# A softmax's last sums taken by column, its reciprocal moved ahead of another step, and three dummy products, in the wide attention stage of an eight-core kernel

## Chip, cores, metric

One Trainium2 chip (trn2), all eight cores, two dies of four (cores 0 to 3 and 4 to 7). Each core runs the same program on its own sequence. The metric is the device time of the slowest core in microseconds (us), lower is better.

## What is computed

Eight layers on `x` of shape (8, 512, 128), one sequence of 512 rows for each core, with LN the layer norm without weights:

```
x = x + patch_attention(LN(x))     # patches of 128 rows, 16 heads of 8
x = x + product_key_ffn(LN(x))
x = x + wide_attention(LN(x))      # the stage that changes
x = x + product_key_ffn(LN(x))
x = x + attention(LN(x)); x = x + linear_ffn(LN(x)); x = x + attention(LN(x)); x = x + linear_ffn(LN(x))
```

The stage that changes, cut to what matters:

```
def _L0_attn_b_ref(x, kernel, WO):        # x: 512 x 128, h = 16 heads, d = 64
    q, k, v = (einsum('bsm,hmd->bhsd', x, kernel[n]) for n in range(3))
    scores = einsum('bhsd,bhtd->bhst', q, k) * (1.0 / (d * d * h))
    attn = softmax(scores, axis=-1)
    out = einsum('bhst,bhtd->bhsd', attn, v)
    out = transpose(out, (0, 2, 3, 1)).reshape(b, s, d * h)
    return einsum('bsf,fm->bsm', out, WO[0])
```

## The kernel before, in words

The engines are TensorE (PE, the matrix products), VectorE (DVE), ScalarE (ACT), GpSimd (POOL) and SyncE (SP, which issues DMAs). Each stage writes out by hand what each engine does, in its order, and semaphores are all that ties the engines together. An engine runs its instructions in the order in which they are issued, so one that waits holds all behind it. `x` stays in SBUF as 128 partitions x 4 tiles x 128.

The wide attention takes the 16 heads in 8 pairs; a pair's two heads (h = 0, 1) lie on the upper and the lower 64 rows or columns of the array and run side by side. For each pair:

- `projection` (L1652): q and k, 64 x 512 for each head, three products of the split operands; ACT copies the first part (`first_part`, L1507), DVE takes what is left (`second_part`, L1547, "`q_b`", "`k_b`").
- `scores_for_max` (L1665), four tiles t: the scores with a query in each partition, 128 x 1024 for both heads; DVE reduces them to the row maxima (`maxima`, L1552). When the four are there, PE transposes them (`turn_maxima`, L1671), DVE copies them to a row (`max_row`, L1560) and SP's DMA puts it into `max_rows` (L1466).
- `scores_for_exp` (L1689), four tiles kt: the transposed scores less the maximum, four pairs of instructions; ACT takes the exponential (`exponential`, L1520) into `probs`, with keys in the partitions and the 512 queries along the free axis.
- `weigh_values` (L1706): `probs` times v into a bank of 128 x 512; POOL adds the four tiles of `probs` (`add_exponentials`, L1493 and L1496), and `add_sums` (L1720) multiplies that sum with a 128 x 64 matrix of ones, so that each query's sum stands in all 64 rows of its head. DVE inverts the sums (`invert_sums`, L1568) in two halves of 256 columns and multiplies (`normalise`, L1574).
- `project_out` (L1744): the normed pair times the output weights, summed over the pairs in the two banks `ps_y`; after the last one DVE adds the result to `x` (`add_out`, L1580), which releases the next stage.

The loop has 8 steps of 4 units. Step s does the scores for the exponential of pair s, the scores for the maximum of pair s + 1 (and tile 0 of s + 2), the values of pair s - 1 and, in units 0 and 1, the projections of pair s + 2. In every unit PE's order is: scores for the exponential, scores for the maximum, values; then in unit 2 the transpose of the maxima, in unit 1 the sums of pair s - 1, then projections, values of v (`values`, L1637) in some unit 3s, and in steps 6 and 7 the output projections of earlier pairs. DVE's order in a unit is: the maximum; in units 0 and 1 the second part of q or k; in unit 2 `max_row`; in units 1 and 2 a half of the reciprocals; in unit 3 the normalisation.

The last pair has no sums by POOL beyond its first two tiles: `add_last_sums` (L1733) adds three parts with the ones matrix on PE, four instructions each; then DVE goes through four tiles, each a reciprocal of 128 x 128, a product of 128 x 128, and PE's output projection of that tile behind it.

Products of 32-bit floats (f32) come as two instructions each, those of the split type (fp32r) as one.

The lead-in, ahead of the loop: PE transposes the normed `x` (L1753), waits until DVE has split it (`xb_done`), projects q and k of pairs 0 and 1 between the four scores for the maximum of pair 0 and two `values`, transposes the maxima of pair 0, does `scores_for_max(1, 0)`, and the loop's first scores wait for the DMA of the maxima. `keep_clock_up` (L732) puts products of the identity on a bank that is not read, two of them ahead of the transposes; each product is a 128 x 128 by 128 x 512 one in f32, so two instructions:

```
for n in range(products):
    pe.matmul(bank, ident[:], ident[:].unsqueeze(1).to_broadcast([P, TILES, P]), start=True, stop=True)
```

In `matmul(out, a, b)` a is loaded as weights and b streams through.

## Time and profile before

| what | value |
|---|---|
| median of three runs | 487.84 us (485.6 to 490.13) |
| the profiled execution's own time | 487.89 us |
| its span, slowest core (core 6) | 486.1 us |
| spans of the eight cores | 479.1 to 486.1 us |
| PE, DVE, ACT, POOL busy on core 6 | 425.3, 297.8, 222.4, 89.5 us |

The span goes from a core's first to its last instruction; the time holds 1.8 us more. Start times are from the span's start. The page is that of core 6, and the groups below are of core 6 where they name no other. PE's matmuls overlap, so a row's duration runs beyond the start of the next row. PEld is PE's weight load. The granted clock is the share of TensorE's full speed that the chip allowed in a stretch: 1.00 is 2.4 GHz and 0.50 is 1.2 GHz. "Idle before" in brackets is the time in which the engine stood, and what released it.

### The profile page before, as it was taken

To read this page: it belongs to the slowest core of one execution; us is meant where nothing else is said; L and a number is where in the kernel's file an instruction comes from. 1 tells how busy PE (TensorE), PEld (TensorE's weight loads), DVE (VectorE), ACT (ScalarE), POOL (GpSimd) and SP (SyncE) were. 2 spreads that over 40 slices of the span, in tenths; PEclk is the share of its full clock that TensorE was granted. 3 is DMA by queue.
4 is the path that set the end of the run, shared out by engine and by line. 5 is a ranking of instruction groups with operands and counts; after the bars stand their busy time and mean duration, and the time that the engine had idled before them with its cause. 6 is when DMAs were issued, how large, how long until landed. Compare 5 with 4: busy or idle time off the path is not lost.

```text
span 486.1 us, 6191 instructions; the slowest of 8 cores (479.1 to 486.1 us)
## 1 busy us (share of the span) xinstructions
PE 425.3 (87%) x2194; PEld 230.4 (47%) x2194; DVE 297.8 (61%) x676; ACT 222.4 (46%) x416; POOL 89.5 (18%) x91
## 2 busy tenths in 40 slices
PE   6688698996788998898997978999999869999984
PEld 3465435993453444344543358854433245443332
DVE  3551379666657556646436896758897054889803
ACT  2354358443353433342220593355777415577740
POOL 3800100004065444445421000010000021000001
PEclk8755997887788888888997979995599997559998
DMA  4510340000000000000002100000000000000000
GB/s 102 103 20 3 72 102 0 2 1 0 0 2 0 0 2 1 2 0 2 0 1 56 20 1 1 1 0 1 3 1 2 1 1 0 1 2 3 1 1 22
DMA packets 14382, 6.50 MB, mean 13 GB/s; under 512 B 9008, under 2 KB 13744, under 8 KB 14352
## 3 DMA queue, kind: packets, MB, share of 16 engines
q1 hardware_dynamic: 13680, 4.66, 4.3%
q0 software_dynamic: 672, 1.45, 1.5%
q8 instruction: 18, 0.29, 0.2%
q14 instruction: 12, 0.10, 0.1%
HBM read 5.71 MB, written 0.26 MB: 12 GB/s over the span
## 4 chain that ended last, share of the span: by engine, by line
PE 68%; DVE 17%; ACT 5%; issue 5%; DMA 2%; POOL 1%; DVEq 0%; ACTq 0%; SPq 0%; POOLq 0%
PE banks L597 11%; PE banks L1689 7%; PE banks L664 7%; PE banks L1706 6%; PE banks L1143 4%; PE banks L545 4%; PE banks L1652 3%; DVE wide_rowmax L1552 3%; PE banks L1154 3%; DVE ffn_pair L943 2%; PE banks L673 2%; PE banks L640 2%; PE banks L604 2%; DVE ffn_top L1023 2%; PE banks L1665 2%
## 5 line engine op out<-in xcount | busy, mean ns | idle before, releaser
L464 DVE TENSOR_REDUCE attn_rowmax<-banks 128x1 f32<-128x512 f32 x128 | 81.4, 681 | 16.1 <-PE banks L597 15.7
L409 ACT ACTIVATE attn_probs<-banks 128x512 f32<-128x512 f32 x128 | 67.8, 602 | 25.2 <-PE banks L604 25.0
L597 PE MATMUL banks<-attn_k_rows,attn_q_rows 64*128 64x512 f32 x128 | 63.6, 583 | 0.4 <-DVE attn_rowmax L464 0.4
L764 POOL TENSOR_TENSOR norm_rstd<-norm_var_eps,power 128x4 f32<-128x4 f32 x8 | 9.1, 1140 | 292.8 <-DVE norm_var_eps L757 292.8
L604 PE MATMUL banks<-attn_q_rows,attn_k_rows 64*128 64x512 f32 x128 | 59.5, 544 | 0.9 <-ACT attn_probs L409 0.9
L1520 ACT ACTIVATE wide_probs<-banks 128x512 f32<-128x512 f32 x64 | 34.7, 595 | 53.1 <-PE banks L1689 53.1
L1552 DVE TENSOR_REDUCE wide_rowmax<-banks 128x2 f32<-128x1024 f32 x32 | 38.5, 1203 | 19.8 <-PE banks L1665 19.7
L597 PEld LDWEIGHTS banks<-attn_k_rows,attn_q_rows 64*128 64x128 f32 x128 | 26.8, 240 | 34.6 <-issue 23.8
L1496 POOL TENSOR_TENSOR wide_part_sums<-wide_part_sums,wide_probs 128x512 f32<-128x512 f32 x28 | 35.0, 1270 | 26.0 <-ACT wide_probs L1520 26.0
L1706 PE MATMUL banks<-wide_probs,wide_v 128*64 128x512 f32 x128 | 37.9, 681 | 0.0
L1568 DVE RECIPROCAL wide_rsum<-banks 128x256 f32<-128x256 f32 (+1 forms) x18 | 28.1, 1564 | 10.9 <-PE banks L1720 8.2
L664 PE MATMUL banks<-attn_probs,spread_v_one 128*32 128x512 f32 x256 | 34.5, 629 | 0.0
L604 PEld LDWEIGHTS banks<-attn_q_rows,attn_k_rows 64*128 64x128 f32 x128 | 25.1, 220 | 8.4 <-issue 5.0
L1493 POOL TENSOR_TENSOR wide_part_sums<-wide_probs 128x512 f32<-128x512 f32 x16 | 20.0, 1270 | 43.5 <-ACT wide_probs L1520 43.5
L1143 PE MATMUL banks<-ffn_diag,ffn_gate 128*128 128x128 f32 x192 | 25.0, 292 | 0.0
L1143 PEld LDWEIGHTS banks<-ffn_diag,ffn_gate 128*128 128x128 f32 x192 | 24.2, 207 | 0.1
L988 ACT ACTIVATE ffn_gate<-ffn_pair,ffn_neg_best 128x512 f32<-128x512 f32 x32 | 20.4, 707 | 7.6 <-PE banks L1148 7.6
L1048 DVE SCALAR_TENSOR_TENSOR ffn_gate<-ffn_pair,ffn_best,ffn_gate 128x512 f32<-128x512 f32 x32 | 21.9, 741 | 0.0
L732 PE MATMUL banks<-ident 128*128 128x512 f32 x30 | 18.7, 746 | 3.7 <-POOL ident L1821 1.5
L1689 PE MATMUL banks<-wide_q_a,wide_k_a 64*128 64x512 f32 x64 | 17.5, 542 | 1.1 <-DMA wide_max_rows<-wide_maxT 1.1
L943 DVE TENSOR_TENSOR ffn_pair<-ffn_sim 128x2048 f32<-128x2048 f32 x8 | 18.3, 2283 | 0.0
L460 DVE TENSOR_REDUCE patch_rowmax<-banks 128x4 f32<-128x512 f32 x16 | 10.8, 681 | 9.6 <-PE banks L596 9.6
(249 smaller groups left out, 715.4 us busy)
## 6 DMA issues: line engine op xcount, KB each, us to landing
wide_w_q_whole<-in_L_attn_b_kernel_dram SPq DMA_DIRECT2D x1, 512.0 KB, 4.9
wide_w_k_whole<-in_L_attn_b_kernel_dram SPq DMA_DIRECT2D x1, 512.0 KB, 6.5
wide_w_v_whole<-in_L_attn_b_kernel_dram SPq DMA_DIRECT2D x1, 512.0 KB, 7.9
wide_w_wo<-in_L_attn_b_WO_dram SPq DMA_DIRECT2D x2, 256.0 KB, 6.2
lin_w_w<-in_L_ffn_W_dram SPq DMA_DIRECT2D x2, 256.0 KB, 3.0
attn_q_rows<-attn_maxT SPq DMA_DIRECT2D x32, 2.0 KB
x<-in_L_attn_a_x_dram SPq DMA_DIRECT2D x1, 256.0 KB, 2.6
ffn_w_wq<-in_L_ffn_Wq_dram SPq DMA_DIRECT2D x1, 256.0 KB, 4.4
```

The lines of the kernel that those rows point to most:

```text
L409: act.activation(probs[:, slot, first:first + SEQ], ps_exp[(UNITS * step + unit) % 3], ACT.Exp, scale=D ** -0.5).then_inc(exp_done, 1)
L464: dve.tensor_reduce(rowmax[:, step % 2, u:u + 1], bank, AX.X, ALU.max).then_inc(max_done, 1)
L597: return pe.matmul(bank, q[:, tile(unit)], k, start=True, stop=True)
L604: return pe.matmul(bank, k[:, tile(unit)], q, start=True, stop=True)
L664: last = pe.matmul(pv_banks[group][32 * j:32 * (j + 1), :], lhs, probs[:, slot, SEQ * kt:SEQ * (kt + 1)], start=(kt == 0), stop=(kt == TIL ...
L1143: pe.matmul(ps_gate[b][:, P * c:P * (c + 1)], gate[:, b, h, P * c:P * (c + 1)], diag[:, b, h, :], start=(h == 0 and c == 0), stop=False)
L1496: last = pool.tensor_tensor(part, part, p[:, kt, :], ALU.add)
L1520: act.activation(probs[:, pair % 2, h, kt, :], ps_exp[h], ACT.Exp, scale=SCALE).then_inc(exp_done, 1)
L1552: dve.tensor_reduce(rowmax[:, pair % 2, :, t], ps_max.rearrange("p (h k) -> p h k", h=2), AX.X, ALU.max).then_inc(max_done, 1)
L1568: dve.reciprocal(rsum[:, columns], bank[:, columns]).then_inc(rsum_done, tiles.stop - tiles.start)
L1689: last = pe.matmul(ps_exp[h], left, right, start=(n == 0), stop=(n == 3))
L1706: last = pe.matmul(pv_bank(pair)[rows(h), :], v[:, kt, D * head:D * (head + 1)], probs[:, pair % 2, h, kt, :], start=(kt == 0), stop=(kt = ...
```

## The change

It has three parts, all in the wide attention.

- In the loop, `add_sums` goes from unit 1 to unit 0, and on DVE `invert_sums` goes ahead of `second_part`.
- The last pair: the sums are taken by column. Each of 24 products has a 128 x 128 tile of the probabilities as its weights and one column of ones as what streams, and adds into one of 8 columns (tile and head) of `ps_last_sums`. DVE inverts the 128 x 8 block once. `spread_last` turns each column into 64 equal rows by a product of the broadcast column with the identity, for two tiles at a time; ACT copies each half to `rsum`, DVE multiplies each half of 256 columns, and `project_out` follows in halves. The two additions to `x` come last.
- The lead-in has three more `keep_clock_up` of one product: behind the transposes, ahead of the transpose of pair 0's maxima (with a wait for the first copied v), and behind `scores_for_max(1, 0)`.

```diff
--- before.py
+++ after.py
@@ -1388,6 +1388,7 @@
         probs = s.sb("probs", [P, 2, 2, TILES, SEQ])
         part_sums = s.sb("part_sums", [P, 2, 2, SEQ])
         rsum = s.sb("rsum", [P, SEQ])
+        rsum_last = s.sb("rsum_last", [P, 2 * TILES])
         normed = s.sb("normed", [P, PAIRS, SEQ])
 
         ps_max = program.banks[:, 0:2 * SEQ]
@@ -1398,6 +1399,7 @@
         ps_sums = s.ps()
 
         ps_y = (ps_proj["q"], ps_proj["k"])
+        ps_spread = (ps_sums, ps_exp[0])
         ps_turned = ps_heads_max[0]
         ps_last_pv, ps_last_sums = ps_heads_max
         first_banks = {("q", 0): ps_exp[0], ("k", 0): ps_exp[1], ("q", 1): ps_proj["k"], ("k", 1): ps_pv}
...
@@ -1539,6 +1544,12 @@
                         first_part("qk"[u], step + 2)
                     if value_at(step, u) is not None:
                         copy_v(value_at(step, u))
+            for half in range(2):
+                act.wait_ge(spread_full, half + 1)
+                if half == 0:
+                    act.wait_ge(normed_done, TILES * LAST)
+                act.activation(rsum[:, 2 * P * half:2 * P * (half + 1)], ps_spread[half][:, 0:2 * P], ACT.Copy)\
+                    .then_inc(spread_done, 1)
 
         @s.vector
         def _(dve):
@@ -1560,18 +1571,17 @@
                 dve.tensor_copy(maxT[:, pair % 2, :], ps_turned[0:2 * TILES, 0:P]).then_inc(maxT_done, 1)
 
             def invert_sums(pair, tiles):
-                bank = ps_last_sums if pair == LAST else ps_sums
                 columns = slice(P * tiles.start, P * tiles.stop)
                 dve.wait_ge(sums_full, pair + 1)
                 if pair:
                     dve.wait_ge(normed_done, TILES * pair)
-                dve.reciprocal(rsum[:, columns], bank[:, columns]).then_inc(rsum_done, tiles.stop - tiles.start)
+                dve.reciprocal(rsum[:, columns], ps_sums[:, columns]).then_inc(rsum_done, tiles.stop - tiles.start)
 
             def normalise(pair, tiles):
                 columns = slice(P * tiles.start, P * tiles.stop)
                 dve.wait_ge(pv_full, pair + 1)
                 dve.wait_ge(rsum_done, TILES * pair + tiles.stop)
-                dve.tensor_tensor(normed[:, pair, columns], pv_bank(pair)[:, columns], rsum[:, columns], ALU.mult)\
+                dve.tensor_tensor(normed[:, pair, columns], ps_pv[:, columns], rsum[:, columns], ALU.mult)\
                     .then_inc(normed_done, tiles.stop - tiles.start)
 
             def add_out(half):
@@ -1606,20 +1616,24 @@
                 for u in range(TILES):
                     if max_unit_at(step, u) is not None:
                         maxima(*max_unit_at(step, u))
-                    if u < 2 and step + 2 < PAIRS:
-                        second_part("qk"[u], step + 2)
                     if u == 2 and step + 1 < PAIRS:
                         max_row(step + 1)
                     if u in (1, 2) and step:
                         invert_sums(step - 1, slice(2 * (u - 1), 2 * u))
+                    if u < 2 and step + 2 < PAIRS:
+                        second_part("qk"[u], step + 2)
                     if u == 3 and step:
                         normalise(step - 1, slice(0, TILES))
-            for t in range(TILES):
-                invert_sums(LAST, slice(t, t + 1))
-                normalise(LAST, slice(t, t + 1))
-                if t == 2:
-                    add_out(0)
-            add_out(1)
+            dve.wait_ge(sums_full, PAIRS)
+            dve.reciprocal(rsum_last[:], ps_last_sums[:, 0:2 * TILES]).then_inc(rsum_last_done, 1)
+            for half in range(2):
+                columns = slice(2 * P * half, 2 * P * (half + 1))
+                dve.wait_ge(pv_full, PAIRS)
+                dve.wait_ge(spread_done, half + 1)
+                dve.tensor_tensor(normed[:, LAST, columns], ps_last_pv[:, columns], rsum[:, columns], ALU.mult)\
+                    .then_inc(normed_done, 2)
+            for half in range(2):
+                add_out(half)
 
         @s.tensor
         def _(pe):
@@ -1730,9 +1744,26 @@
                     pe.wait_ge(exp_done, 2 * (TILES * LAST + n + 2))
                 for h in range(2):
                     source = part_sums[:, LAST % 2, h, :] if n == 0 else probs[:, LAST % 2, h, n + 1, :]
-                    last = pe.matmul(ps_last_sums[rows(h), :], ones[:], source, start=(n == 0), stop=(n == 2))
+                    for t in range(TILES):
+                        column = 2 * t + h
+                        last = pe.matmul(ps_last_sums[:, column:column + 1], source[:, tile(t)], ones[:, 0:1],
+                                         start=(n == 0 and column == 0), stop=(n == 2 and column == 2 * TILES - 1))
                 if n == 2:
                     last.then_inc(sums_full, 1)
+
+            def spread_last(half):
+
+                if half == 0:
+                    pe.wait_ge(rsum_last_done, 1)
+                    pe.wait_ge(rsum_done, TILES * LAST)
+                    pe.wait_ge(exp_done, 2 * TILES * PAIRS)
+                for t in range(2):
+                    for h in range(2):
+                        column = 2 * (2 * half + t) + h
+                        last = pe.matmul(ps_spread[half][rows(h), tile(t)],
+                                         rsum_last[:, column:column + 1].to_broadcast([P, D]), ident[:],
+                                         start=True, stop=True)
+                last.then_inc(spread_full, 1)
 
             def project_out(pair, tiles):
                 if pair == 0:
@@ -1740,7 +1771,7 @@
                     pe.wait_ge(b_done["k"], PAIRS)
                     pe.wait_ge(v_done, 2 * FIRST_V)
                 for t in tiles:
-                    pe.wait_ge(normed_done, TILES * pair + (t + 1 if pair == LAST else TILES))
+                    pe.wait_ge(normed_done, TILES * pair + (2 * (t // 2 + 1) if pair == LAST else TILES))
                     last = pe.matmul(ps_y[t // 2][:, tile(t % 2)], normed[:, pair, tile(t)], wo[:, pair, :],
                                      start=(pair == 0 and t % 2 == 0),
                                      stop=(pair == LAST and t % 2 == 1))
@@ -1752,6 +1783,7 @@
                 pe.wait_ge(xn_done, t + 1)
                 last = pe.transpose(ps_proj["q"][:, tile(t)], xn[:, t, :], ident[:])
             last.then_inc(xnT_full, 1)
+            keep_clock_up(pe, ps_pv, ident, 1)
             pe.wait_ge(xb_done, 1)
             pe.wait_ge(w_b_done, 1)
             projection("q", 0)
@@ -1766,8 +1798,11 @@
             values(0)
             scores_for_max(0, 3)
             values(1)
+            pe.wait_ge(v_done, 1)
+            keep_clock_up(pe, ps_sums, ident, 1)
             turn_maxima(0)
             scores_for_max(1, 0)
+            keep_clock_up(pe, ps_sums, ident, 1)
             pe.wait_ge(minus_set, 4)
 
             for step in range(PAIRS):
@@ -1781,7 +1816,7 @@
                         turn_maxima(step + 1)
                     if step == LAST and u:
                         weigh_values(LAST, u - 1)
-                    if u == 1 and step:
+                    if u == 0 and step:
                         add_sums(step - 1)
                     if step == LAST and u == 3:
                         add_last_sums(0)
@@ -1796,6 +1831,8 @@
                         project_out(4 + u, range(TILES))
             add_last_sums(2)
             weigh_values(LAST, 3)
+            spread_last(0)
+            spread_last(1)
             project_out(PAIRS - 2, range(TILES))
             project_out(LAST, range(TILES))
 
```

## Rows read from the trace of the kernel before

**Rows 1.** The page, part 4: shares of the chain that ended last, by engine.

```profile
PE 68%; DVE 17%; ACT 5%; issue 5%; DMA 2%; POOL 1%; DVEq 0%; ACTq 0%; SPq 0%; POOLq 0%
```

**Rows 2.** Spans and mean granted clock of the cores, three of eight.

```profile
...
core 0: 484.5 us, clock 0.856
...
core 5: 479.4 us, clock 0.858
core 6: 486.1 us, clock 0.827
```

**Rows 3.** Windows, core 6: busy us (count) by engine, then granted clock, DMA share, GB/s.

```profile
...
24.00:48.00 24.00, 20.64 (x226) 14.63 (x226) 8.75 (x20) 11.27 (x21) 0.46 (x1) 0.50 0.07 13
114.50:117.50 3.00, 2.93 (x6) 1.83 (x6) 0.64 (x1) 0.60 (x1) 0.00 (x0) 0.50 0.00 0
128.30:131.30 3.00, 3.00 (x12) 2.12 (x13) 1.06 (x2) 1.09 (x2) 0.00 (x0) 0.50 0.00 0
157.70:174.50 16.80, 15.38 (x71) 6.95 (x70) 10.22 (x11) 6.13 (x11) 7.54 (x7) 0.81 0.00 0
227.40:250.00 22.60, 22.29 (x136) 11.67 (x135) 10.21 (x8) 6.51 (x12) 10.01 (x8) 1.00 0.00 1
```

**Rows 4.** Windows, core 0: a drop, a period with one, a period without.

```profile
...
154.30:157.00 2.70, 2.70 (x9) 0.55 (x6) 2.14 (x3) 1.09 (x2) 1.81 (x2) 0.50 0.01 2
169.70:186.30 16.60, 14.81 (x70) 6.43 (x71) 10.29 (x10) 6.14 (x11) 7.46 (x7) 0.90 0.00 1
186.30:201.40 15.10, 13.30 (x71) 6.08 (x71) 10.19 (x10) 6.14 (x11) 7.53 (x7) 1.00 0.01 2
```

**Rows 5.** Timeline, PE of core 6: start us, us, instruction, [idle before].

```profile
...
150.73 0.43 PE L1665 MATMUL banks<-wide_k_a,wide_q_a 64*128 64x512 f32 x2
151.09 1.28 PE L1706 MATMUL banks<-wide_probs,wide_v 128*64 128x512 f32 x4
153.79 0.29 PE L1671 MATMUL banks<-ident,wide_rowmax 128*8 128x128 f32 x1 [1.42 <-DVE wide_rowmax L1552]
```

**Rows 6.** Waits of core 6, 128 to 262 us: us in total, times, longest.

```profile
...
PE banks L1671 <- DVE wide_rowmax L1552: 8.7, 7, 1.4
```

**Rows 7.** Timeline of DVE, core 6, the same unit.

```profile
...
150.30 0.69 DVE L1547 TENSOR_TENSOR wide_k_b<-banks,wide_k_a 128x512 fp32r<-128x512 f32 x1 [2.67 <-ACT wide_k_a L1507]
150.91 1.75 DVE L1568 RECIPROCAL wide_rsum<-banks 128x256 f32<-128x256 f32 x1
152.57 1.16 DVE L1552 TENSOR_REDUCE wide_rowmax<-banks 128x2 f32<-128x1024 f32 x1
```

**Rows 8.** Timeline of PE, core 0, the same wait at full clock.

```profile
...
153.03 0.27 PE L1671 MATMUL banks<-ident,wide_rowmax 128*8 128x128 f32 x1 [1.79 <-DVE wide_rowmax L1552]
```

**Rows 9.** Timeline of POOL, core 6, the last sums of pair 1.

```profile
...
156.06 2.51 POOL L1496 TENSOR_TENSOR wide_part_sums<-wide_part_sums,wide_probs 128x512 f32<-128x512 f32 x2 [1.97 <-ACT wide_probs L1520]
```

**Rows 10.** Timeline of PE, core 6, lead-in.

```profile
...
108.41 2.36 PE L732 MATMUL banks<-ident 128*128 128x512 f32 x4 [0.47 <-DVE x L1069]
...
114.54 1.65 PE L1652 MATMUL banks<-wide_xnT_part,wide_w_q_parts 128*128 128x512 f32 x3 [1.41 <-DVE wide_xnT_part L1593]
...
125.74 0.30 PE L1671 MATMUL banks<-ident,wide_rowmax 128*8 128x128 f32 x1 [0.32 <-DVE wide_rowmax L1552]
...
128.11 0.77 PE L1689 MATMUL banks<-wide_q_a,wide_k_a 64*128 64x512 f32 x2 [1.06 <-DMA wide_max_rows<-wide_maxT]
```

**Rows 11.** Timeline, core 6, end of the stage.

```profile
...
252.83 1.03 PE L1733 MATMUL banks<-wide_part_sums,wide_ones 128*64 128x512 f32 x4
...
255.62 0.96 DVE L1568 RECIPROCAL wide_rsum<-banks 128x128 f32<-128x128 f32 x1 [2.69 <-PE banks L1733]
...
258.29 0.30 PEld L1744 LDWEIGHTS banks<-wide_w_wo,wide_normed 128*128 128x128 f32 x2 [0.73 <-DVE wide_normed L1574]
...
261.92 0.42 DVE L1580 TENSOR_TENSOR x<-x,banks 128x256 f32<-128x256 f32 x1 [0.83 <-PE banks L1744]
```

**Rows 12.** The chain that ended last, core 6: start us, us, what.

```profile
...
267.14 1.61 PE banks L1118 x2
```

More of the change, by code:

```diff
@@ L1431, in wide_attention @@
         normed_done = s.sem("normed_done")
+        rsum_last_done = s.sem("rsum_last_done")
+        spread_full = s.sem("spread_full")
+        spread_done = s.sem("spread_done")
         y_full = s.sem("y_full")
```

## Prediction

> **What bounds the kernel now.** I read the page's shares of the chain first: 68% of the span is TensorE (PE) and 17% VectorE (DVE) [rows 1], so an idle microsecond of PE is worth looking for. Then the cores: the slowest is core 6 with 486.1 us, core 0 has 484.5 [rows 2]. The profiled execution took 487.89 us, 1.8 more than that span, and stands on the median of 487.84; the sum below is made for core 6 and against 487.89. Third, the windows, for the clock. Core 6 holds a granted clock of 0.81 in the wide stage's main loop and 1.00 from about 227 us, with three us at 0.50 (the lower level, 1.2 GHz) at 114.5 and again at 128.3 [rows 3]. Core 0 runs the same loop at 1.00 (2.4 GHz), but falls to 0.50 for about 2.7 us after most of its waits: a step's period is 16.6 us with such a drop and 15.1 without [rows 4].
>
> What a step waits for shows in the timeline of PE. In its unit 2 PE finishes the values' products (start 151.09, 1.28 long, so 152.37) and stands 1.42 us until the transpose of the row maxima can start at 153.79 [rows 5]. The seven such waits of the loop are 8.7 us [rows 6]: five of 1.42 (steps 1 to 5), one of 1.3 in step 0 and one of 0.3 in step 6. DVE's timeline says why: the row maximum of this unit starts at 152.57, directly behind a reciprocal of 1.75 us that began at 150.91, behind `k_b` [rows 7], while its scores were there from 151.2 (L1665, 150.73 and 0.43 long [rows 5]). On core 0 the same wait is 1.79 us [rows 8], as its PE is faster.
>
> **The change, part by part.**
>
> *Sums one unit earlier, reciprocal ahead of the second part.* The four instructions of L1720 move from unit 1 to unit 0, so DVE can take the reciprocal right behind unit 1's maximum, in the 2.67 us in which it now waits for `k_a` [rows 7]. Unit 1 is shorter by the four sums, some 1.0 us (as four of the same kind in the tail, below), so that hole shrinks to 1.6. The reciprocal takes 1.66 (150.91 to the maximum's start at 152.57), so it fills the hole and `k_b` starts on time or 0.05 later. `k_b` ends at 150.9 by the present clock of events, and the maximum is wanted at 151.2: 0.3 us to spare. The queue moved past is just `k_b`, whose reader is a step away. So the maximum starts at 151.20 instead of 152.57, and the transpose at 152.5 instead of 153.79, 0.1 behind PE's own work. Gain on core 6: 5 x (1.42 - 0.1) = **6.6 us**. Steps 0 and 6 have no reciprocal in front and gain nothing. What is late next is PE itself. What the moved sums wait for: POOL's last add of the pair runs 156.06 to 158.57 [rows 9], and PE would ask at 160.5, behind unit 0's values' products; with the shorter wait both move, and 1.9 us stay. Were that cover gone, each us late would cost a us per step. On core 0 PE's unit is about 0.6 us shorter, so `k_b` ends some 0.4 us too late, and with the 0.3 us that DVE's reduction outlasts the values' products there, about 0.7 of the 1.79 us stays. But most drops should go as well: even 1.8 us of standing isn't always followed by one (the period of 15.1, [rows 4]). Then core 0 gains 5 x 1.1 plus four drops of 1.5, some 11.5 us, and is no longer close to being slowest.
>
> *Three dummy products in the lead-in.* One is half of the 2.36 us that four instructions take [rows 10], 1.0 to 1.2 us at 0.81, twice at half clock. The first stands in the 1.41 us in which PE waits for `xnT_part`, 114.54 [rows 10]: it is covered. The second stands before the transpose of pair 0's maxima, where PE is idle for 0.32 us only [rows 10]: the transpose, and the DMA of its row behind it, come 1.1 - 0.3 = **0.8 us later**. The third stands where PE waits 1.06 us for that DMA [rows 10]: it just covers itself, with 0.1 to spare or too much. What they can bring is the clock: behind the two gaps PE has 3.0 us at 0.50 where 0.81 is around it [rows 3], and each such stretch costs up to 3.0 x (1 - 0.50/0.81) = 1.15 us. I take 1.1 each, as PE ends nearly all waits there. Sum of this part: 0.8 - 1.1 - 1.1 = **-1.4 us**; from both sides +0.9 (no clock won) and -2.2 (and the second hidden).
>
> *The last pair's sums by column.* Away go twelve instructions of L1733, 252.83 to 255.41, 2.6 us, and DVE's chain of four reciprocals of 0.96 and products, which now ends the stage at 262.34 [rows 11]. In come 24 products, 48 instructions, each with a weight load of 128 columns and one moving column. The trace has none such. Two weight loads of this size with nothing ahead of them last 0.30 us with 0.19 for the last, so they follow at 0.11 us [rows 11]: 48 x 0.11 = 5.3 us. Ends for this: 48 x 0.055 = 2.6 if only half of a load shows (the 64-column form), 48 x 0.22 = 10.6 at half clock throughout. I take 0.11, which is the same kind of load. They are all on PE's path, since PE has no idle there. Then, from 252.83: sums to 258.1; four instructions of values' products, 1.0 as L1733's four, 259.1 (the reciprocal of 8 columns is hidden under it); two spreads of 8 instructions, pairs on different columns of the array, 0.55 each by the same 0.11 for a pair with some start, 260.2; the eight of pair 6, 8 x 0.13 = 1.1, 261.3 (ScalarE's two copies and DVE's two products of some 0.4 us each run beside them, without them the last products would wait 1.7 us); the eight of pair 7, 1.0, 262.3; result and last addition (0.42, [rows 11]) 262.8. Against 262.34 that is **+0.5 us**: the DVE chain was replaced by PE work of the same length.
>
> And this PE work is thin. Core 6 shows a clock of 0.50 from 24 to 48 us with PE busy for 20.64 of 24 us, with products that use few rows or columns [rows 3]. One-column products are thinner yet, 5.3 us of them. I take it that the clock falls to 0.50 among them and is back before the stage ends, over some 5 us of PE work: **+2.5 us**. It gives back about 0.7 in the next stage, whose first projection now runs at half speed, 1.61 us for two instructions at 267.14 [rows 12]. This part: +0.5 + 2.5 - 0.7 = **+2.3 us**. From both sides: -1.5 (cheap loads) to +5.
>
> **Sum.** -6.6 - 1.4 + 2.3 = -5.7: core 6 goes from 486.1 to 480.4, and the time to **482.2 us**. Other stages are untouched. Core 0 and those like it come to about 475, if their clock stays.
>
> A rule of the Trainium skill speaks against counting on that. Only cores 6 and 7 hold 0.81 in the loop here, and core 0 holds 1.00 [rows 3, 4]. The skill ("TensorE: Matmul & The Clock Gate", Part 1: The HAM clock gate) says that a peak-current limiter takes a whole die to 13/16 of the clock once three of its cores run dense products. The trace agrees with the level, 0.81, but not with the whole die: core 5, of core 6's die, has a mean of 0.858 as core 0 has 0.856, against core 6's 0.827 [rows 2]. Were it to take the whole chip in the loop, that is part of R4 below.
>
> **The rivals.** *R1, the clock doesn't fall in the new tail.* For it: weight loads keep PE busy all the time. Against: the stretch at 24 us [rows 3]. Time: 482.2 - 2.5 + 0.7 = 480.4. *R2, the dummies cost only.* The clock falls anyway behind the gaps; for it, core 6's clock falls with no visible rule of where, and transposes remain between. Time: 482.2 + 2.2 = 484.4. *R3, no core is at 0.81 in the runs.* Then the slowest is one like core 0: 484.5 - 11.5 + 0.9 = 474, with 1.8 some 476. For it: it is a matter of the other cores' load. Against: the state lasted for 160 us here. *R4, the other side: the denser loop keeps the clock at 0.81 for longer.* It acts from 227 us, where core 6 now has 1.00 [rows 3]: up to the end of the next stage at 315 us there are 88 us, 68% of them PE's [rows 1], and each of these is up to 0.23 longer, say 0.15: +9, so 491. It decides from the point where 0.81 lasts 35 us longer on the slowest core, which cancels half of the gain; on more cores but no longer, it changes little, since their step at 0.81 without waits is 16.7 - 1.3 = 15.4 us, under the 16.6 that core 0 has now [rows 4]. Against it: steps 6 and 7 are the densest of the loop and ran at 1.00. *R5, the moved sums find POOL late* or DVE's new order makes another wait as long as the old. Then nothing of the 6.6 comes: 488.8. The margins above speak against it.
>
> **How the numbers follow.** The forecast, 482.2 us, gets 0.38; R1 0.22; R2 0.14; R3 0.11; R4 0.09; R5 0.06. About 1% is what a measurement of this kernel tells from no change: below 483.0 is faster, above 492.7 slower. Faster: 0.8 of the forecast's share, all of R1 and R3, a little of R2: 0.66. Slower: half of R4 and a bit of R5, 0.07. The same: 0.27. The range leaves out the far part of R3, R4 and R5: 475.5 to 488.
>
> **What would show it.** In the changed profile, on a core at 0.81: the five waits of L1671 at 0.1 to 0.2 instead of 1.42, and a step's period of 15.4 instead of 16.75; on a core at 1.00: waits of 0.7, no 0.50 within the steps, period near 14. In the lead-in: 0.81 or more at the two gaps, and the transpose's idle gone. In the tail: loads 0.11 apart for 5.3 us, half a clock behind them. The prediction is wrong if PE's idle reappears ahead of the sums or of the scores, or if the 48 instructions are much cheaper or dearer than 5 us.

## The result, and the profile after

The kernel after takes 473.95 us (median of four runs, 473.52 to 476.16), the one before 487.76 beside it (four runs, 485.6 to 490.13): a ratio of 0.9725, interval 0.9671 to 0.9780. The gain is 13.8 us where 5.6 were forecast; 473.95 lies below the range of 475.5 to 488. The profiled execution took 473.52 us. In many executions told of below (nearly all of sessions B and C, with every kernel) some pairs of cores run at a granted clock of 0.81 for fifty microseconds or more, as core 6 did before, and such a pair alone can set a run's time; stretches are therefore compared on cores that hold 1.00 there, unless 0.81 is said.

The spans and mean clocks of the kernel after, three cores of eight [rows 2], and the chain's shares [rows 1]:

```profile
...
core 0: 466.6 us, clock 0.894
...
core 5: 471.7 us, clock 0.870
core 6: 470.3 us, clock 0.881
```

```profile
PE 69%; DVE 17%; issue 5%; ACT 5%; DMA 2%; POOL 2%; DVEq 0%; ACTq 0%; POOLq 0%
```

No core is near the 0.827 of core 6 before, and the shares are the old ones: PE is still most of the chain. Lines have moved; L1685 is the transpose of the maxima (L1671 before), L1720 the values, L1563 the row maximum, L1578 the reciprocal, L1749 the sums by column. The waits of core 5, 120 to 245 us (us in total, times, longest), where core 6 had 8.7 us before [rows 6]:

```profile
...
PE banks L1685 <- DVE wide_rowmax L1563: 3.5, 7, 1.3
```

And the same unit (unit 2 of a step) on core 0, PE first and DVE behind it [rows 5, 7, 8]:

```profile
...
172.78 0.40 PE L1679 MATMUL banks<-wide_k_a,wide_q_a 64*128 64x512 f32 x2
173.10 1.08 PE L1720 MATMUL banks<-wide_probs,wide_v 128*64 128x512 f32 x4
174.55 0.27 PE L1685 MATMUL banks<-ident,wide_rowmax 128*8 128x128 f32 x1 [0.37 <-DVE wide_rowmax L1563]
```

```profile
...
171.07 1.75 DVE L1578 RECIPROCAL wide_rsum<-banks 128x256 f32<-128x256 f32 x1
172.74 0.63 DVE L1558 TENSOR_TENSOR wide_k_b<-banks,wide_k_a 128x512 fp32r<-128x512 f32 x1
173.28 1.21 DVE L1563 TENSOR_REDUCE wide_rowmax<-banks 128x2 f32<-128x1024 f32 x1
```

The reciprocal now stands ahead of `k_b`, and the maximum starts at 173.28, a tenth after its scores are there (172.78 + 0.40). Of the wait of 1.79 us, 0.37 is left.

Windows of core 0: the loop, two of the new tail, and one in the next stage (us, busy us and count of PE, PEld, DVE, ACT, POOL; granted clock, DMA share, GB/s) [rows 4]:

```profile
...
137.00:215.00 78.00, 75.86 (x409) 35.52 (x409) 56.00 (x55) 33.85 (x61) 43.10 (x35) 1.00 0.01 1
...
237.00:239.00 2.00, 2.00 (x14) 2.00 (x14) 0.00 (x0) 0.00 (x0) 0.00 (x0) 0.67 0.00 0
239.00:243.00 4.00, 4.00 (x21) 2.75 (x22) 0.21 (x1) 0.00 (x0) 0.00 (x0) 0.50 0.00 0
...
270.00:273.00 3.00, 3.00 (x16) 3.00 (x15) 2.90 (x11) 3.00 (x8) 0.00 (x0) 0.50 0.00 0
```

The loop holds 1.00 without a drop. The tail loses the clock from 237 us, in the middle of the one-column products, of which the second row here has 32:

```profile
...
233.59 1.95 PE L1749 MATMUL banks<-wide_ones,wide_part_sums 128*128 128x1 f32 x16
235.40 4.89 PE L1749 MATMUL banks<-wide_ones,wide_probs 128*128 128x1 f32 x32
240.22 1.97 PE L1720 MATMUL banks<-wide_probs,wide_v 128*64 128x512 f32 x4
```

The first sixteen follow at 1.81 / 16 = 0.113 us, at 1.00. The 32 take 4.82, and behind them the values' products, 1.0 us for four elsewhere, take 1.8 at 0.50.

With the old tail the clock falls too, near its end. It is seen in `e4`, the changed kernel with the tail of before (below), whose last addition ends at 245.0 us on core 0:

```profile
...
240.00:243.00 3.00, 1.26 (x7) 0.69 (x5) 2.79 (x6) 0.00 (x0) 0.00 (x0) 1.00 0.00 0
243.00:245.00 2.00, 0.80 (x2) 0.50 (x2) 0.94 (x4) 0.00 (x0) 0.00 (x0) 0.51 0.00 0
```

But there PE mostly stands and DVE's chain is what ends last [rows 11], so half a clock costs little. In the new tail the fall comes earlier, and PE works through all of it.

To see where the time went, each core's span is cut at starts of rows of PE's and DVE's timelines: *ahead* up to the first `wide_xn`, *lead* from there to pair 0's transpose of the maxima, *step 0* from there to pair 1's, *loop* to pair 7's, *tail* to the end of the last addition to `x`, *next* the FFN behind it (to the first normed tile of the stage after it), *rest* to the end. Means in us; of before, cores 0 to 5, which hold 1.00 in the loop; of after, all eight:

| | ahead | lead | step 0 | loop | tail | next | rest | span |
|---|---|---|---|---|---|---|---|---|
| before | 110.6 | 15.7 | 11.4 | 94.7 | 27.9 | 50.9 | 170.8 | 481.9 |
| after | 110.8 | 14.0 | 9.8 | 81.5 | 31.6 | 52.3 | 169.5 | 469.5 |
| difference | +0.2 | -1.7 | -1.6 | -13.2 | +3.7 | +1.4 | -1.3 | -12.4 |

The slowest full-clock core before was core 0 with 484.5, the slowest core now has 471.7: 12.8 us less. Core 6, at 486.1, stood only 1.6 above core 0; with it the 14.4 us of the profiled executions are complete.

### The profile page after: what moved, and what is told of

The parts are those of the page before. It is cut to its first block, busy times and chain, and to the rows that moved or that the text cites. A ratio compares the mean times of both kernels' runs of the same rounds, so it can differ in the third digit from the quotient of the medians.

```text
span 471.7 us, 6300 instructions; the slowest of 8 cores (466.6 to 471.7 us)
## 1 busy us (share of the span) xinstructions
PE 417.3 (88%) x2252; PEld 230.0 (49%) x2252; DVE 293.7 (62%) x671; ACT 223.5 (47%) x418; POOL 89.9 (19%) x91
## 4 chain that ended last, share of the span: by engine, by line
PE 69%; DVE 17%; issue 5%; ACT 5%; DMA 2%; POOL 2%; DVEq 0%; ACTq 0%; POOLq 0%
PE banks L597 11%; PE banks L664 7%; PE banks L1703 7%; PE banks L1720 5%; PE banks L1143 4%; PE banks L545 4%; DVE wide_rowmax L1563 3%; PE banks L1154 2%; PE banks L673 2%; DVE wide_rsum L1578 2%; PE banks L640 2%; PE banks L604 2%; DVE ffn_pair L943 2%; DVE ffn_top L1023 2%; PE banks L1775 2%
## 5 line engine op out<-in xcount | busy, mean ns | idle before, releaser
L464 DVE TENSOR_REDUCE attn_rowmax<-banks 128x1 f32<-128x512 f32 x128 | 81.4, 681 | 16.1 <-PE banks L597 15.7
L1563 DVE TENSOR_REDUCE wide_rowmax<-banks 128x2 f32<-128x1024 f32 x32 | 38.8, 1212 | 14.4 <-PE banks L1679 14.1
L1720 PE MATMUL banks<-wide_probs,wide_v 128*64 128x512 f32 x128 | 34.8, 630 | 0.0
L1578 DVE RECIPROCAL wide_rsum<-banks 128x256 f32<-128x256 f32 x14 | 24.3, 1739 | 3.4 <-PE banks L1734 3.4
L732 PE MATMUL banks<-ident 128*128 128x512 f32 x36 | 20.7, 691 | 3.7 <-POOL ident L1858 1.5
L477 DVE RECIPROCAL attn_rsum<-banks 128x16 f32<-128x16 f32 x8 | 2.0, 246 | 23.3 <-PE banks L673 23.3
```

What stands on the lines that cost most here:

```text
L464: dve.tensor_reduce(rowmax[:, step % 2, u:u + 1], bank, AX.X, ALU.max).then_inc(max_done, 1)
L1563: dve.tensor_reduce(rowmax[:, pair % 2, :, t], ps_max.rearrange("p (h k) -> p h k", h=2), AX.X, ALU.max).then_inc(max_done, 1)
L1578: dve.reciprocal(rsum[:, columns], ps_sums[:, columns]).then_inc(rsum_done, tiles.stop - tiles.start)
L1720: last = pe.matmul(pv_bank(pair)[rows(h), :], v[:, kt, D * head:D * (head + 1)], probs[:, pair % 2, h, kt, :], start=(kt == 0), stop=(kt = ...
```

## The experiments

A session is one chip, with the kernel before run among the others. Session A: `e1` to `e4`, before 488.65 us. Session B: `e5`, `e6`, `e7`, `e9`, before 496.2 us. Session C: `e8`, `e10`, `e11`, `e12`, before 503.08 us. Whole times tell little in B and C, and the stretches are read in their place. The kernel after has whole times only from its own session, so it is compared with the experiments by stretches.

**The three parts, each alone, and the first with the third.** Theory: the loop's gain is that of a full-clock core, the tail costs. Rival: much of the gain comes from the tail or the lead-in.

`e1_loop_alone`:

```diff
 DVE:  if u in (1, 2) and step: invert_sums(...)      # now ahead of second_part
-PE:   if u == 1 and step: add_sums(step - 1)
+PE:   if u == 0 and step: add_sums(step - 1)
```

> The loop's part alone: sums one unit earlier and the reciprocal ahead of the second part; tail and lead-in as before. Theory A (the slowest core runs its loop at full clock, and the gain is the five shorter waits plus the clock drops that went with them): 5 x 1.4 + 4 x 1.5, some 13 us, ratio 0.973 or below; waits of L1671 at 0.37, period 13.7 us. Theory B (the gain is the waits alone, as on a core at 0.81): 6.6 us, ratio 0.986, and drops to 0.50 remain in the steps. Theory C (much of the 13.8 us comes from the lead-in and the tail): under 5 us, ratio above 0.99.

Measured: 471.59 us, ratio 0.9650 (0.9607 to 0.9692). Loop 81.5 on all cores, the rest of the stage as before (lead 15.7, step 0 11.4, tail 28.0). Of the 17.1 us 13.2 are in the loop; *rest*, which no edit touches, is 3.0 shorter.

`e2_tail_alone`: before with the sums by column, `spread_last` and the halves.

> The tail's part alone: the last pair's sums by column; loop and lead-in as before. Theory A (the one-column products are dear and pull the clock down): from the last L1671 to the last addition to x 31.6 us instead of 27.8, so +3.8 less up to 1 us given back in the next stage: +3, ratio 1.006. Theory B (my sum without a fall of the clock): +0.5, ratio 1.001. Theory C (the tail helps, by what follows it): below 0.998.

Measured: 493.51 us, ratio 1.0085 (1.0044 to 1.0125). The cores form two groups. On 0, 1, 2 and 5 the tail is 31.6 and *next* 52.3; on 3, 4, 6 and 7 they are 30.0 and 49.7. Core 0 and core 3, the second part of the column sums:

```profile
...
253.81 4.52 PE L1749 MATMUL banks<-wide_ones,wide_probs 128*128 128x1 f32 x32
```

```profile
...
254.14 3.89 PE L1749 MATMUL banks<-wide_ones,wide_probs 128*128 128x1 f32 x32
```

and their clocks further on, from 256 and from 260 us (both have 0.50 between them):

```profile
...
256.00:258.00 2.00, 2.00 (x14) 2.00 (x13) 0.00 (x0) 0.00 (x0) 0.00 (x0) 0.63 0.00 0
...
260.00:263.00 3.00, 3.00 (x23) 2.65 (x20) 0.85 (x2) 0.77 (x2) 0.00 (x0) 0.50 0.00 0
```

```profile
...
256.00:258.00 2.00, 2.00 (x19) 1.99 (x18) 0.00 (x0) 0.00 (x0) 0.00 (x0) 0.88 0.00 0
...
260.00:263.00 3.00, 3.00 (x31) 2.83 (x28) 0.85 (x2) 0.77 (x2) 0.00 (x0) 0.84 0.00 0
```

The same instructions, but on core 3 the clock falls about 1.0 us later (0.88 and 0.63 as means between 1.00 and 0.50) and is back by 261. By these means it is down for 3.4 us on core 3 and for 6.5 or more on core 0. The tail costs 2.1 us there and 3.7 on core 0, against 27.9: the 1.6 between them are half of the 3.1 us. An estimate from these rows: without any fall the new tail would take some 30.0 - 1.7 = 28.3, 0.4 more than the old one. No run shows it. With *next* it costs 0.9 us on the cores of core 3's group (79.7 against 78.8, before's mean) and 5.1 on the others (83.9). The groups differ already in step 0, ahead of any edit (11.2 in core 3's, 11.5 to 11.6 in core 0's).

`e3_dummies_alone`: the three `keep_clock_up` and the wait for `v_done`, nothing else.

> The three dummy products alone. Theory A (they buy clock in the gaps): from the first norm statistics to the first L1671 1.1 us less and from the loop's first product to the transpose of step 0 1.4 us less on full-clock cores, in sum -2 us, ratio 0.996. Theory B (they cost only): +0.8 us, ratio 1.002, and 0.50 remains behind both gaps.

Measured: 483.61 us, ratio 0.9885 (0.9821 to 0.9948). Lead 12.9 to 14.6 on seven cores (16.6 on core 7), step 0 9.8, loop 93.2 to 94.8, tail 27.7 to 28.0.

`e4_loop_dummies_old_tail`: `e1` and `e3` together.

> The changed kernel with the tail of before. Theory A (the tail costs 3 us net): 3 us faster than the changed kernel, 471 us, ratio to before 0.966. Theory B (the tail is neutral): 474 us, ratio 0.972. Theory C (the thin tail hands the next stage a better clock that is worth more than it costs): slower than the changed kernel.

Measured: 467.91 us, ratio 0.9575 (0.9524 to 0.9626), and spans of 460.4 to 464.5: the best ratio of all. Tail plus *next* is 28.0 + 50.3 = 78.3 where after has 31.6 + 52.3 = 83.9. So the new tail takes back 5.6 us of what the other two bring. The chain of core 0 shows where in *next* (start, us, what); first after, then `e4`:

```profile
...
250.62 1.10 PE banks L1118 x2
...
269.02 6.79 PE banks L1154 x32
```

```profile
...
249.81 1.16 PE banks L1118 x2
...
268.26 3.84 PE banks L1154 x32
```

The first projection (1.61 before on core 6 [rows 12]) isn't the difference; the 32 products of L1154 are, with the clock at 0.50 from 270 to 273 us (window above). On five cores of after L1154 takes 5.2, and the clock falls once more behind it (core 2: 0.57 from 286 to 290 us). In `e2` core 0 has 5.36 there, and core 3 3.84. But the new tail isn't needed for it. The kernel before has it as well: PE's rows of core 0 and of core 1,

```profile
...
283.09 5.47 PE L1154 MATMUL banks<-ffn_w_wd,ffn_mlp_hidden 128*128 128x128 f32 x32 [2.90 <-DVE ffn_mlp_hidden L1074]
```

```profile
...
284.94 3.84 PE L1154 MATMUL banks<-ffn_w_wd,ffn_mlp_hidden 128*128 128x128 f32 x32 [2.90 <-DVE ffn_mlp_hidden L1074]
```

Ahead of L1154 PE stands 2.90 us on both, and in after and `e4` too (2.89 to 2.90). On some cores half a clock follows, on others none; in the profile after all eight are hit, in that of `e4` none.

**Which half of the loop's edit.** Theory: both are needed, as the prediction has it. Rival: one of them alone is enough.

`e5_sums_early_only`: only PE's line of `e1`. `e6_dve_order_only`: only DVE's.

> Only PE's side of the loop's part: the sums in unit 0, DVE's order as before (second part, then reciprocal). Theory A (both are needed: the reciprocal still stands behind the wait for k_a, and so in front of the maximum): the five waits stay at 1.5 to 1.8 us, time within 2 us of before. Theory B (the earlier sums are enough): waits 0.4, the full 17 us of the loop's kernel.

> Only DVE's side: the reciprocal ahead of the second part, the sums still in unit 1. Theory A (the reciprocal now waits for the sums, which end about 1 us later than the maximum of unit 1, and k_b for the reciprocal): the reciprocal starts at about 1.2 us before k_b did, the maximum 0.6 us earlier, waits 1.1 to 1.2 us instead of 1.79, 3 us of waits and perhaps some of the drops: ratio 0.985 to 0.994. Theory B: no gain without the earlier sums, ratio 1.00.

Measured: `e5` 495.9 us and `e6` 487.02 (481.9 to 495.07), both without an interval that tells. By the stretches it is plain: the loop is 94.7 in `e5` and 81.3 in `e6`. `e5` keeps the wait,

```profile
...
153.59 0.27 PE L1671 MATMUL banks<-ident,wide_rowmax 128*8 128x128 f32 x1 [1.77 <-DVE wide_rowmax L1552]
```

and `e6` has it down to 0.33. PE and then DVE of `e6`, core 0:

```profile
...
178.78 0.27 PE L1671 MATMUL banks<-ident,wide_rowmax 128*8 128x128 f32 x1 [0.33 <-DVE wide_rowmax L1552]
```

```profile
...
175.29 1.76 DVE L1568 RECIPROCAL wide_rsum<-banks 128x256 f32<-128x256 f32 x1 [0.70 <-PE banks L1720]
176.97 0.63 DVE L1547 TENSOR_TENSOR wide_k_b<-banks,wide_k_a 128x512 fp32r<-128x512 f32 x1
177.51 1.21 DVE L1552 TENSOR_REDUCE wide_rowmax<-banks 128x2 f32<-128x1024 f32 x1
```

With the sums still in unit 1, DVE waits 0.70 us for them, and the maximum comes no later for it: its scores (start 177.05, 0.40 long) end at 177.45. The rival holds for DVE's half; PE's half of the edit buys nothing. What was expected of `e6` missed as well: waits of 1.1 to 1.2 us, where they are 0.33.

**How much of the loop's gain is the wait, how much the clock.** `e7_waits_filled` keeps before's order and its waits, and fills them in steps 1 to 5 with a product whose result isn't used:

```diff
+                    if u == 2 and 1 <= step < PAIRS - 2:
+                        pe.wait_ge(b_done["k"], step + 3)
+                        keep_clock_up(pe, ps_proj["k"], ident, 1)
                     if u == 2 and step + 1 < PAIRS:
                         turn_maxima(step + 1)
```

> The kernel before with one dummy product of 0.9 us inside each of the five waits, on the bank of k, which is read by then. The maxima come no earlier, so only the clock can change. Theory A (about half of the loop's gain is the clock drops that follow the waits): no 0.50 in steps 1 to 5, the loop from the second L1671 to the last 88.5 us instead of 94.7, ratio 0.987. Theory B (the drops have another cause than the wait in front of them): 94.7 us stay, ratio 1.00.

Measured: 496.22 us, no interval that tells. The loop is 88.6 on all eight cores. PE of core 0, and its windows, `e7` first and before behind it:

```profile
...
151.39 1.08 PE L1706 MATMUL banks<-wide_probs,wide_v 128*64 128x512 f32 x4
152.40 1.12 PE L732 MATMUL banks<-ident 128*128 128x512 f32 x2
154.26 0.27 PE L1671 MATMUL banks<-ident,wide_rowmax 128*8 128x128 f32 x1 [0.74 <-DVE wide_rowmax L1552]
```

```profile
...
142.00:220.00 78.00, 74.15 (x376) 33.02 (x375) 53.08 (x52) 32.30 (x59) 40.10 (x32) 1.00 0.00 1
```

```profile
...
142.00:220.00 78.00, 69.04 (x343) 30.58 (x339) 49.44 (x48) 29.38 (x53) 36.42 (x30) 0.93 0.00 1
```

The maximum comes as late as before (1.12 + 0.74 of dummy and standing, where 1.79 us of standing were), yet the clock stays at 1.00 instead of 0.93. The starts of the transposes on core 0, from pair 1's to pair 7's, are apart (us):

```
before  14.95 16.64 16.63 15.09 16.65 14.65   sum 94.6
e7      14.98 15.10 15.08 15.10 15.08 13.23   sum 88.6
after   13.57 13.68 13.66 13.66 13.66 13.22   sum 81.5
```

Of the 13.2 us, 6.1 are four drops of the clock (three of 1.55 and one of 1.42), and 7.1 are five waits shorter by 1.42 (1.79 - 0.37).

**The tail.** `e8_dense_work_between` is after with full products put between the column sums; theory: they hold the clock. Rival: it falls all the same.

```diff
                         add_last_sums(0)
+                        project_out(PAIRS - 2, range(TILES))
                         add_last_sums(1)
...
-            project_out(PAIRS - 2, range(TILES))
```

> The changed kernel with the output projection of pair 6 (8 instructions, 1.1 us, in both kernels anyway) put between the first and the second third of the sums by column. Theory A (the clock falls because of the row of one-column products, and 1.1 us of full products in it is enough to hold it): no 0.50 in the tail, from the last L1685 to the last addition 28.3 instead of 31.6 us. Theory B (the fall only comes later, since 5.3 us in all stay thin): it starts about 1.1 us later, the tail takes 31 to 31.6 us. Theory C (weight loads alone set the tail): no fall matters, 31.6 stays with loads 0.11 us apart throughout.

Measured: 486.9 us (475.07 to 506.14), no ratio. The tail is 31.7 to 33.4, longer than after's. Core 0, timeline and windows:

```profile
...
236.09 1.14 PE L1775 MATMUL banks<-wide_w_wo,wide_normed 128*128 128x128 f32 x8
237.07 5.55 PE L1749 MATMUL banks<-wide_ones,wide_probs 128*128 128x1 f32 x32
```

```profile
...
235.00:240.00 5.00, 5.00 (x41) 5.00 (x40) 0.00 (x0) 0.00 (x0) 0.00 (x0) 0.85 0.00 0
240.00:245.00 5.00, 5.00 (x25) 3.75 (x26) 0.21 (x1) 0.00 (x0) 0.00 (x0) 0.50 0.00 0
...
268.00:274.00 6.00, 3.58 (x32) 3.58 (x32) 5.86 (x18) 5.99 (x12) 0.00 (x0) 1.00 0.01 3
```

The clock falls at about 238.5 (0.85 as a mean of 1.00 and 0.50), 0.8 us later than in after, where the sums also began 0.7 earlier, and it stays down through 245. The theory falls: 1.1 us of full products did not hold the clock. The tail is longer for a second reason as well: PE now stands ahead of pair 7's projection, where pair 6's was in after,

```profile
...
246.42 1.17 PE L1775 MATMUL banks<-wide_w_wo,wide_normed 128*128 128x128 f32 x8 [0.59 <-DVE wide_normed L1633]
```

so the run doesn't say what full products in that place are worth by themselves. *Next* is 49.7 on three cores, without a drop at L1154 (core 0 above), and 51.1 on five, with one (core 2: 0.57 from 272 to 276 us). Tail and *next* together are 82.0 to 84.5, after's 83.9 among them.

`e9_old_tail_sums_first` is `e4` with the last sums ahead of the last two values' products, and DVE's chain in halves: two reciprocals of 256 columns run while PE multiplies.

```diff
-                    if step == LAST and u:
+                    if step == LAST and u in (1, 2):
                         weigh_values(LAST, u - 1)
...
             add_last_sums(2)
+            weigh_values(LAST, 2)
             weigh_values(LAST, 3)
```

> The loop's part and the dummies, with the tail of before put in another order: on PE the values' product of the last pair's tile 2 goes behind the three ones products, and DVE takes two reciprocals of 256 columns first and the products behind them. Theory A (the old tail ends on DVE's chain, which can start 0.9 us earlier and saves single starts): from the last L1671 to the last addition 25.8 instead of 28.0 us, 2.2 us faster than with the tail of before, 466 us. Theory B (PE is as late as DVE there): no difference from it, 468 us.

Measured: 479.17 us, ratio 0.9655 (0.9603 to 0.9707). The tail is 25.8 on every core, 2.2 us under the old one and 5.9 under the new. DVE and PE of core 0:

```profile
...
236.85 3.37 DVE L1568 RECIPROCAL wide_rsum<-banks 128x256 f32<-128x256 f32 x2 [1.88 <-PE banks L1733]
```

```profile
...
236.58 1.89 PE L1706 MATMUL banks<-wide_probs,wide_v 128*64 128x512 f32 x8
238.40 1.16 PE L1744 MATMUL banks<-wide_w_wo,wide_normed 128*128 128x128 f32 x8
240.55 1.16 PE L1744 MATMUL banks<-wide_w_wo,wide_normed 128*128 128x128 f32 x8 [1.00 <-DVE wide_normed L1574]
```

The reciprocals (3.4 us) run beside 2.9 us of products, and PE stands 1.00 us.

**The lead-in, one dummy.** Theory: the first dummy alone restores the clock of the projections, and step 0 stays. Rival: the second one is what shortens the lead-in. `e10_first_dummy_only` is before with the first of the three.

> Only the first of the three dummies, behind the transposes. Theory A (it alone restores the clock of the projections): from the first normed tile to the first L1671 the same 14.0 us as with all three, from 15.7, and from there to the transpose of step 0 still 11.2 to 11.6. Theory B (the second dummy is what shortens the lead-in): 15.7 stays. Either way at most 2 us of time, ratio 0.996 to 1.00.

Measured: 499.23 us, ratio 0.9947 (0.9839 to 1.0055), inconclusive by itself. The stretches on the six full-clock cores: lead 13.5 to 14.3, mean 13.7; step 0 12.4, which was 11.4 and was expected to stay so. The loop's first scores, core 0, behind their wait of 1.11 us for the DMA:

```profile
...
126.95 0.66 PE L1689 MATMUL banks<-wide_q_b,wide_k_a 64*128 64x512 f32 x2
127.37 0.66 PE L1689 MATMUL banks<-wide_q_a,wide_k_b 64*128 64x512 f32 x2
```

They stand 0.42 apart, 0.23 in after: behind the second gap the clock is down. The first dummy alone takes 2.0 off the lead-in and costs 1.0 in step 0, so it brings 1 us of the 3.3.

**A control, and the parts put together.** `e11_before_again` is before, unchanged.

> The kernel of before once more, as a control and for a profile without 0.81 in the loop, if it comes so. Theory A (0.81 is a state that pairs of cores fall into in some executions, whatever the kernel): any pattern of pairs. With all cores at 1.00 the slowest loop is 94.7 us, its wait of L1671 1.79, and the spans differ from the first profile by 2 us or less. Theory B (the kernel before always brings 0.81 to a pair): 0.81 in the loop again.

Measured: 505.81 us (two runs). Cores 6 and 7 hold 1.00 in the loop (94.6), the other six 0.81 (98.3 to 98.7). It is another pattern than the first profile's; and that the kernel before doesn't always bring 0.81 is seen in session A, where no core of its nine executions has a mean under 0.846.

`e12_dve_order_new_tail` is `e9` with PE's sums back in unit 1: DVE's order, the three dummies and the tail of `e9`.

> The best parts together: only DVE's order changed in the loop, the three dummies, and the old tail with its sums first and two reciprocals of 256 columns. Theory A (the parts add up: 13.4 of the loop, 3.1 of the lead-in, 2.2 of the tail): 18 to 22 us under before, ratio 0.957 to 0.963, and 8 us under the changed kernel. Theory B (with the lead-in's better clock the loop falls back somewhere): loop over 82 us.

Measured: 490.47 us (479.38 to 491.48), no ratio. Its cores in the profiled execution:

```profile
core 0: 463.1 us, clock 0.886
core 1: 464.2 us, clock 0.880
core 2: 486.6 us, clock 0.790
core 3: 484.2 us, clock 0.796
...
```

Cores 0, 1, 4 and 5 have loop 81.3, tail 25.8 and spans of 463 to 467: the parts add up there, and with the sums in unit 1 the loop is again 0.2 shorter than in `e9` (81.5). Cores 2, 3, 6 and 7, at 0.81, have a loop of 91.9, and in it no wait is shown (core 2):

```profile
...
182.79 0.29 PE L1671 MATMUL banks<-ident,wide_rowmax 128*8 128x128 f32 x1
```

## Why the prediction was wrong in size, point by point

**The failed step is the choice of the core.** The sum was made for core 6, at 0.81, as if a kernel's slowest core were one like it. It was a condition of two cores in one execution. The mean clocks of before in session A bear this out: nine executions of 486.43 to 490.5 us, all cores between 0.846 and 0.872, and spans up to 488.7. None of the four executions of the kernel after has a core with a mean under 0.868. The profile had it too: core 0, at full clock, was 1.6 us short of core 6. What counts is the gain of such a core, and that was the text's second sum. This is R3, held at 0.11, with some 476; it happened, at 473.95. That 476 came so near is in part luck: it has 11.5 + 1.4 - 2.3 = 10.6 us of gain, and its terms measured 13.2 + 3.3 - 5.1 = 11.4, too little gain in two of them against too little cost in the third.

**The loop at 0.81: right.** Forecast: a period of 15.4 instead of 16.75, 6.6 us. Such cores in `e9` and `e12`: 15.44, hence 5 x 1.31 = 6.6. No execution of the kernel after shows a loop at 0.81.

**The loop at 1.00: a size off.** Forecast: 11.5, as five waits shorter by 1.1 and four drops of 1.5. Measured: 13.2. The drops came out at 6.1 (`e7`); the waits shrank by 1.42, since 0.37 and not 0.7 stays. `k_b` ends too late by 0.1 us, not 0.4; the other 0.3 are DVE's reduction, which outlasts the values' products, as forecast. The drops are longer than the 2.7 us read in [rows 4]: from 154.2 to 157.7 us the clock of core 0 before is 0.51 in the mean.

**Why the wait goes: half right.** The reciprocal ahead of `k_b` is the cause. That the sums had to come a unit earlier for it was wrong (`e5`, `e6`): the gap ahead of `k_b` also holds the projection and ScalarE's copy, which start when the sums are done. In `e6` these end at 176.72, and the reciprocal, from 175.29 to 177.05, runs beside them.

**The lead-in: sign right, -1.4 forecast, -3.3 measured at 1.00.** The first dummy's term was near, 1.1 forecast and 1.0 measured in the sum of both stretches. The second dummy delays the transpose by some 0.3 us (lead 13.7 in `e10`, 14.0 with all three), not 0.8. The mis-sized term is the clock behind the second gap: step 0 falls from 12.4 to 9.8 when dummies 2 and 3 are there, 2.6 us and not 1.1 (1.6 of it against before's 11.4). At 0.81 the whole is 14.1 + 11.6 before (core 6) and 13.6 + 10.5 in `e12`: -1.6, near the forecast.

**The tail: the work right, the clock's share too small.** Loads 0.11 apart, the fall to 0.50 among them, and a cost are as foretold: +3.0 forecast for the stage, +3.7 measured. The +0.5 for the exchange of work agrees with the 0.4 estimated from `e2`; it is the +2.5 for the clock that was mis-sized, some 3.3 by the same estimate. The 0.7 to be given back by the next stage was the wrong way round: L1118 takes 1.10 against 1.16 in `e4`, and *next* grew by 1.4 (2.0 against `e4`), with half a clock at L1154. That term had no row for the 2.90 us which PE stands ahead of L1154. Why half a clock follows this wait on some cores and not on others stays open: the kernel before has it on core 0 and not on core 1, `e8` on five cores of eight. Open is, too, whether anything keeps the clock up among the one-column products, as nothing tried did.

**The rivals.** R1 (no fall in the tail) and R2 (dummies cost only) are refuted by the windows and by `e3`; R5 (a new wait) by the 0.37. R4 (0.81 lasts longer in a denser loop) didn't occur: in the profile after only cores 2 and 3 have 0.81, for some 3 us ahead of the wide stage, and it appears with the kernel before just so (`e11`).

**Left over.** The untouched *rest* is 1.3 us shorter after, and 3.0 in `e1`. It varies from 169.2 to 173.0 among cores 0 to 5 of before itself; what sets it there wasn't tried. By whole times the three parts alone come to -17.1, +4.9 and -5.0, so 17.2 us of gain in session A, beside 13.8 for the kernel after in its own session; it wasn't run in A, and the difference isn't explained beyond *rest*.

## What to carry to other kernels

Make the sum for each kind of core the profile shows, and weigh them by how near each is to the slowest; a clock that only two cores have can be one of the execution, and how often it comes differed with the session: in A no core of the kernel before has a mean clock under 0.846 in nine executions, in B and in C some core is under 0.82 in each of eleven. A wait on PE's path costs more than it shows if the clock falls behind it: here 1.4 us of standing and, as a mean of five steps, 1.2 us of clock, and a dummy product gets back only the second. And replacing DVE work by many thin products of PE can lose where reordering gains: reciprocals laid under the last products took 2.2 us off the tail, where the one-column sums added 3.7, by the estimate from `e2` mostly as half a clock that met work of PE and not a wait.

## What the hardware showed that was not expected

- A clock of 0.81 comes and goes with pairs of cores. In `e12` cores 2 and 3 have a mean of 0.790 and 0.796, while 0 and 1 of the same die have 0.886 and 0.880. The Trainium skill ("TensorE: Matmul & The Clock Gate", Part 1: The HAM clock gate) tells of a peak-current limiter that takes the whole die to 13/16; the level agrees with the trace, the reach doesn't. Such a pair's span there was some 20 us longer than the others' 465.
- Of the same wait of 1.8 us some were followed by a drop to 0.50 and some weren't (periods of 16.6 and 15.1), and so with the 2.90 us ahead of L1154 (5.47 us on core 0 before, 3.84 on core 1); the wait of 1.3 in step 0 of the kernel after was followed by none.
- PE busy for all of 237 to 239 us, with nothing but weight loads and one-column products, still lost its clock (0.67, then 0.50).
- The 128 x 8 reciprocal took 0.21 us, those of 128 x 128 0.96 and of 128 x 256 1.75.
